# First attention: where TensorE does the routing steps that borrow a bank of its PSUM ring

**Trace summary.** One profiled execution on the slowest core, in us unless ns is written; L12 is line 12 of the kernel. 1 busy time (PEld: TensorE's weight loads), 2 busy tenths in 40 slices (PEclk: granted clock), 3 DMA queues, 4 the chain that ended last, 5 costly groups with the idle time before them and its releaser, 6 DMA issues. The chain is left out here.

```text
span 624.2 us, 11815 instructions
## 1 busy us (share of the span) xinstructions
PE 543.6 (87%) x3456; PEld 378.2 (61%) x3456; DVE 422.7 (68%) x1474; ACT 386.6 (62%) x828; POOL 262.5 (42%) x249
## 2 busy tenths in 40 slices
PE   3778798888888877895997999999999887999997
PEld 2446566565565555674785666666666555676764
DVE  3286667658666775670664788888888774878863
ACT  3567677767765544662675687778678753455443
POOL 5255554645642881374543603130121402554543
PEclk9699999899988888996999899999999998999999
DMA  9899999797984992445333302210410101000000
GB/s 274 236 341 297 293 308 320 233 323 227 285 253 155 297 335 88 102 145 144 92 91 81 77 2 56 47 43 19 127 35 1 35 1 39 1 18 0 19 18 17
DMA packets 106990, 85.46 MB, mean 137 GB/s; under 512 B 7440, under 2 KB 102672, under 8 KB 106800
## 3 DMA queue, kind: packets, MB, share of 16 engines
q1 hardware_dynamic: 103728, 79.91, 43.6%
q0 software_dynamic: 2192, 4.72, 2.5%
q10 hardware_dynamic: 1008, 0.08, 0.1%
HBM read 39.86 MB, written 36.44 MB: 122 GB/s over the span
## 5 line engine op out<-in xcount | busy, mean ns | idle before, releaser
L273 POOL TENSOR_TENSOR a_Tm<-a_T,a_rowmax 128x512 f32<-128x512 f32 (+1 forms) x58 | 85.1, 1469 | 94.2 <-DVE a_rowmax L348 91.7
L1612 DVE TENSOR_REDUCE a_nmax<-bank 128x2 f32<-128x512 f32 x128 | 87.3, 696 | 21.2 <-PE bank L1837 14.0
L1734 ACT ACTIVATE a_PT<-bank 128x512 f32<-128x512 f32 x128 | 73.9, 608 | 37.3 <-PE bank L1854 37.2
L348 DVE CUSTOM_DVE_ANT_0 a_T<-bank,a_tr 128x128 f32<-128x128 f32 (+1 forms) x256 | 75.2, 353 | 22.5 <-PE bank L645 22.2
L495 ACT COPY a_qe<-bank 128x512 f32<-128x512 f32 x96 | 54.5, 594 | 32.2 <-PE bank L634 29.8
L2518 PE MATMUL bank<-m_s_xparts,m_s_parts 128*128 128x512 f32 x216 | 67.7, 449 | 1.0 <-PEq L2003 0.9
L503 ACT ACTIVATE a_PT<-bank 128x512 f32<-128x512 f32 x96 | 54.5, 606 | 16.2 <-PE bank L654 15.5
L1854 PE MATMUL bank<-a_qm,a_kmask 128*128 128x256 f32 x256 | 62.9, 328 | 1.7 <-DVE a_qm L1621 0.8
L2200 POOL TENSOR_TENSOR m_s_hid<-m_s_scaled,m_s_bcS 128x512 f32<-128x512 f32 x32 | 41.2, 1292 | 49.9 <-DVE m_s_scaled L2338 43.1
L654 PE MATMUL bank<-identity,a_Tm 128*128 128x128 f32 x384 | 55.4, 282 | 7.6 <-ACT a_PT L503 4.2
L1854 PEld LDWEIGHTS bank<-a_qm,a_kmask 128*128 128x128 f32 x256 | 42.3, 191 | 27.0 <-issue 17.6
(11 more groups left out here) (215 smaller groups left out, 1139.1 us busy)
## 6 DMA issues: line engine op xcount, KB each, us to landing
relative_scores<-a_qe SPq DMA_DIRECT2D x32, 512.0 KB
a_tr<-relative_scores SPq DMA_DIRECT2D x32, 512.0 KB, 6.0
relative_scores<-a_qe SPq DMA_DIRECT2D x32, 256.0 KB, 4.7
a_tr<-relative_scores SPq DMA_DIRECT2D x32, 256.0 KB, 4.1
a_kmask<-a_kst SPq DMA_DIRECT2D x64, 128.0 KB, 4.0
m_s_xt<-m_slots SPq DMA_DIRECT2D x22, 128.0 KB, 2.8
m_slots_out<-m_s_ys SPq DMA_DIRECT2D x22, 128.0 KB, 1.9
m_slots<-m_s_zeros SPq DMA_DIRECT2D x6, 384.0 KB, 5.2
```

Source lines behind the costliest of these rows:

```text
L273: nc.gpsimd.tensor_tensor(Tm[:, g % 2, :, c], T[:, g % 2, :, c], rowmax[:, g % 2, t, :].unsqueeze(2).to_broadcast([P, HH, P * (t + 1)]), A ...
L348: ins = nc.vector.tensor_tensor_reduce(out=T[:, g % 2, hh, c], in0=src[:, k * n:k * n + n], in1=tr[:, g, hh, c], scale=1.0, scalar=LOWEST, ...
L1612: nc.vector.tensor_reduce(nmax[:, g % 2, f // 2, c:c + QUAD + 1:QUAD], score_bank(u, f)[:].rearrange("p (h j) -> p h j", j=S), AX.X, ALU.m ...
L1734: nc.scalar.activation(PT[:, g % 2, f].rearrange("p j i -> p (j i)"), stb[f % 2][:], ACT.Exp, scale=SCALE).then_inc(pt_ready, 1)
```

**Timings so far.**

| what | value |
|---|---|
| median of 3 runs | 624.98 us (624.72 to 629.5) |
| profiled execution, its own time | 626.05 us |
| its span | 624.2 us |
| TensorE matmuls busy | 543.6 us (87% of the span) |
| VectorE busy | 422.7 us (68%) |
| ScalarE busy | 386.6 us (62%) |
| GpSimd busy | 262.5 us (42%) |
| mean granted clock of TensorE | 0.953 |

**Computes.**

```python
x = x + L0_xattn(layernorm(x), ctx, ctx, ...)   # 16 heads of 8, relative positions, causal
x = x + L0_ffn(layernorm(x), ...)               # 8 experts, the best 2 of each token
x = x + L1_xattn(layernorm(x), ctx, ctx, ...)   # 16 heads of 8, no mask
x = x + L1_ffn(layernorm(x), ...)               # 16 experts, best 2, and a shared one

# L0_xattn
q, k, v = (heads(query @ Wq + bq), heads(key @ Wk + bk), heads(value @ Wv + bv))
Srel = skew(einsum('bhsd,ld->bhsl', q, Er))
attn = softmax(where(causal, (q @ k.T + Srel) / sqrt(8), -inf))
out = attn @ v

# the routing of L0_ffn
gate_logits = xf @ Wr
w, idx = top_k(gate_logits, 2)
w = softmax(w)
```

**Modification.** In round 6 the ranks are done before the transposes of the batch before, not after them. In rounds 3 and 5 the turned input keeps its place, and the first two score matmuls of group 2 come between it and the fill; the logits are done before the block of weighted values, not after it. The other rounds keep their order.

```diff
                 scores(b, p, 0, third)
+                if more:
+                    lend(b + 1, 4)
                 if begun:
                     transposed(b - 1, 3, third)
                 if more:
-                    lend(b + 1, 4)
                     chunk(*n, 3)
...
                 if begun:
                     weighted(b - 1, 1 - p, 3)
-                if more:
+                if (b + 1, 10) in LENT:
                     lend(b + 1, 10)
+                    scores(b, p, 2, two)
                     relative(*n, 1, third)
-                scores(b, p, 2, two)
+                else:
+                    if more:
+                        relative(*n, 1, third)
+                    scores(b, p, 2, two)
...
                 scores(b, p, 3, two)
+                if more:
+                    lend(b + 1, 14)
                 weighted(b, p, 0)
                 if more:
-                    lend(b + 1, 14)
                     relative(*n, 3, two)
```

**Effect.** New time over old: 0.9916, so faster.

The changed kernel took 622.9 us (median of 10 runs, 618.15 to 624.14) and the kernel before 626.8 us (median of 10 runs, 622.18 to 629.92) beside it. The ratio of after to before is 0.9916, with a 95% interval of 0.9889 to 0.9942: 5.3 us less (3.6 to 7.0), where 1.2 us less had been forecast. The two medians alone lie only 3.9 us apart; the gains in this document go by the ratios and their intervals.

A forecast was written before the change was run, and what follows sets the result against it. TensorE was taken to bound the kernel where the change acts; -2.2 us of waits + 1.0 us lost in round 6 = -1.2 us, from 624.98 to 623.8 us, with 8 chances in 10 between 621.9 and 625.9.

The forecast's parts named there:

- The waits behind the turned input and the logits, 2.2 us, go.: Rounds 3 and 5: moved work fills TensorE's waits for ScalarE's copy, 1.5 us behind turned input, 0.7 us behind logits.
- VectorE got these scores 1.7 us earlier: Rounds 3 and 5: scores reach VectorE about a microsecond earlier; counted as nothing, because TensorE paces what follows.
- An idle of TensorE moves everything behind it by its own length.: Where the change acts: TensorE works in program order, others idle for it; work only reordered, so up to 2.2 us go.
- In round 6 the earlier ranks cost 1.0 us.: Round 6: transposes and exponentiation start later, ScalarE copies the rank behind them, key projection starts late; 1.0 us lost.
- Later waits for VectorE swallow the gains.: After rounds 3 and 5: TensorE's waits swallow their gains, only round 6's loss remains, about 626.0 us; no separate chance given.

The follow-up runs named there:

- second comparison: The changed kernel once more, no edit, against the kernel before: 622.92 us against 627.54, ratio 0.9948 (0.9914 to 0.9982).

**Why the prediction was wrong.**

The direction was right and the size was not: 1.2 us less was forecast, 5.3 us less (3.6 to 7.0) came out, and 3.3 us (1.1 to 5.4) in a second comparison. That the time itself, 622.9 us, came near the forecast 623.8 us is luck: the forecast started from 624.98 us, the median of three runs, and ten runs of the kernel before have a median of 626.8 us.

The main cause of the measured gain is TensorE's granted clock. With the gap behind the turned input filled by two useless score matmuls, and nothing else changed, the kernel went from 627.97 to 623.04 us (ratio 0.9941, 0.9909 to 0.9973, which is 3.7 us less) and its mean granted clock from 0.955 to 0.964. The changed kernel has 0.963 and 0.962 in its two sets of runs.

Two steps failed. The sum had no term for the clock, which made the forecast too small, and its largest term, the 2.2 us of waits, was worth only 1.24 us.

**The waits behind the turned input and the logits, 2.2 us, go.** This went wrong twice.

- The 0.77 us wait behind the turned input is not time to be won. The fill behind it waits for ScalarE's copy and starts 1.42 us after the turned input in both kernels; the next fill of that bank waits for ScalarE again. The chain TensorE, ScalarE, TensorE through one bank of PSUM sets the pace there. The scores fit behind the fill as well as in front of it, and moved ahead they only exchange 0.77 us of idle time for 0.30 and 0.44. In the first two traces VectorE got these scores 1.7 us earlier (1.06 us after the turned input started, where it had been 2.79), and nothing came of it, as the prediction had assumed. At full clock the stretch from the turned input to the next tokens' transposes took 11.94 us before, 11.95 and 11.94 with the scores alone moved, and 11.93 with the useless filler.
- The logits ahead of the weighted values gave more than their wait of 0.37 us: 11.32 against 11.94 us, so 0.62 us in each of two rounds. The logits matmuls were spaced closer as well (0.95 us against 1.06 for the eight). The two rounds give 1.24 us in place of the 2.2 that were counted.

**An idle of TensorE moves everything behind it by its own length.** This is the step that made the forecast too small: the sum left out what an idle stretch does to the clock, a term put at nothing without a reason. In the first trace of before the clock stood at 0.5 for some 3.4 us behind the turned input in both rounds, and matmuls of 0.47 us took 0.76; the stretch took 12.86 and 12.89 us. In a second trace of the same kernel it fell only in round 5: 11.94 us without and 12.89 with it, so 0.95 us each. The profile showed this in the duration of one matmul behind the wait, 0.77 us where its like take 0.40 to 0.50, and I read only the wait. Over all traces the clock fell behind 3 of 6 such gaps, 1.22 and 0.77 us of idle time with only four transposes between (two traces of before, one with the logits alone moved) and behind none of 10 where matmuls filled it. The Trainium skill ("TensorE: Matmul & The Clock Gate", Part 1) says that the array's clock has two levels, set by how busy the engine has lately been, and that the same kernel can meet the switch differently from run to run. The traces agree: between the switches the granted clock reads 1.00 or 0.50 (1.00 from 116 to 118 us and 0.50 from 120 to 122 us in the first trace of before), and the same gap in round 3 brought a fall in one run of before and none in the other.

**In round 6 the earlier ranks cost 1.0 us.** The mechanism was right: ScalarE copied the ranks only behind the exponentiation (190.70 and 191.28 us). The size was 0.71 us. The key projection waited 1.04 us for ScalarE's rank copy where it had waited 0.40 us, and 0.71 us was passed on to the later scores (10.31 and 10.32 us against 9.60 twice). With the ranks put back the wait was 0.40 us again, and the whole kernel took 622.36 us, no difference that the runs can show.

**The sum as measured.** The useful part is -1.24 + 0.71 = -0.5 us. The rest is clock. A line fitted to 136 runs, with one slope for all and an offset for each kernel in each comparison, gives 4.4 us less (3.7 to 5.0) for each 0.01 of mean granted clock; from 0.955 to 0.963 that is about 3.5 us. Together that is 4.0 us, an estimate, inside both intervals. At equal clock the same fit leaves 0.4 us less with the gap filled and 0.1 us less with the scores alone moved, 1.8 us less with the logits alone, 1.9 us less with scores and logits moved but not the ranks, and 1.0 us less for the changed kernel in its second comparison, each give or take about 1.1 us, which agrees with the stretches.

**Later waits for VectorE swallow the gains.** This way to a slower end did not come: the lead of the changed kernel at the key projection of round 6 was 2.14 us, and at the next wait for VectorE still 2.14 us.

What stays open: the two places account for part of the clock only. Two falls saved at 0.95 us each are 1.9 us at most. A mean clock of 0.953 over 624.2 us is about 59 us at 0.5 in the first trace of before, and 0.964 over 621.3 us with the gap filled is about 45 us; of the 14 us between them the two stretches of 3.4 us behind the turned inputs are half. The rest lies further on, in work whose order was not changed. In round 6 both traces of before had a fall that cost 0.95 us, and the trace with the gap filled had none (the changed kernel has it in both of its traces). Then come the end of the first attention, where both traces of before have a clock of 0.91 and the six others 1.00, and the second layer's experts, where both of before have 0.85, the one with the ranks back 0.90 and the others 0.88. The first trace of before:

```profile
236.00:256.00 20.00, 14.70 (x108) 8.85 (x108) 11.14 (x51) 9.69 (x26) 6.54 (x8) 0.91 0.35 87
...
280.00:350.00 70.00, 58.34 (x314) 45.05 (x312) 35.77 (x103) 38.13 (x104) 33.51 (x34) 0.85 0.36 98
```

And the first of the changed kernel:

```profile
236.00:256.00 20.00, 14.74 (x121) 9.77 (x114) 11.05 (x53) 10.71 (x27) 5.19 (x6) 1.00 0.34 80
...
280.00:350.00 70.00, 58.75 (x315) 44.08 (x313) 36.78 (x103) 39.90 (x108) 33.32 (x34) 0.88 0.35 93
```

From 206 to 236 us it is the other way in these two: 0.89 before and 0.83 after. That a filled gap at 118 us goes with a higher mean clock was measured in 12 runs against 35; how it reaches the later stages was not, and the counts of 3 of 6 and 0 of 10 are small. Nor is the gap all that changes the clock: with the logits alone moved it stays open, and the mean clock was 0.960.

**What to carry to other kernels.**

Before a wait is booked as a gain, ask what its end hangs on: here the fill behind it hung on ScalarE's copy whatever TensorE did, and the work moved in came out of the next gap. Look at the durations of the matmuls behind a wait and at the granted clock there: a doubled duration is a cost of the gap that no wait row shows. A run with useless work in the gap, in which nothing is moved, tells the two apart cheaply. Then look for other places where the clock differs, far behind the change too, before all of the gain is put down to the one gap.

**What the runs showed of the hardware that was not expected.**

Added work made the kernel faster: two extra score matmuls in each of two rounds, 0.71 us a pair, took 0.6% off 628 us. Two executions of the same kernel differed in whether the clock fell behind the same gap. And runs of one kernel spread over 9 us (622.34 to 631.35 us for 35 runs of before) along their mean granted clock (0.964 for the fastest, 0.951 for the slowest), so a difference of 0.7 us between two orders can be read from a trace and not from their times.
